# Vision tower with a routed feed-forward on one core: loading of the first images in two pieces, first routing ahead of the last output projection, last group's chain first in the routed stage

**Trace summary.** One profiled execution on the slowest core, in us unless ns is written; L12 is line 12 of the kernel. 1 busy time (PEld: TensorE's weight loads), 2 busy tenths in 40 slices (PEclk: granted clock), 3 DMA queues, 4 the chain that ended last, 5 costly groups with the idle time before them and its releaser, 6 DMA issues.

```text
span 711.2 us, 16309 instructions
## 1 busy us (share of the span) xinstructions
PE 656.7 (92%) x6477; PEld 540.0 (76%) x6477; DVE 369.4 (52%) x920; ACT 221.2 (31%) x462; POOL 197.9 (28%) x266
## 2 busy tenths in 40 slices
PE   0698999999999999999999999986898989999995
PEld 0585786886886886787788588675787978999994
DVE  0225458459548647846845844957644723232321
ACT  0315136227326325525523722531231101111110
POOL 2152105104204202410510420421613251333421
PEclk9989999999999999999999999996699979999998
DMA  7871130140031032013023000004991599999500
GB/s 177 304 215 25 46 91 2 40 123 0 29 110 23 29 88 45 29 44 88 0 74 88 0 29 2 1 31 168 376 373 64 199 380 378 379 366 344 177 12 1
DMA packets 47255, 88.02 MB, mean 124 GB/s; under 512 B 2782, under 2 KB 35071, under 8 KB 45296
## 3 DMA queue, kind: packets, MB, share of 16 engines
q1 hardware_dynamic: 42672, 76.55, 33.4%
q0 software_dynamic: 3632, 9.37, 3.9%
q10 hardware_dynamic: 912, 1.57, 0.8%
HBM read 74.89 MB, written 13.50 MB: 124 GB/s over the span
## 4 chain that ended last, share of the span: by engine, by line
PE 88%; DMA 4%; DVE 4%; issue 1%; ACT 1%; POOL 1%; ACTq 0%; DVEq 0%; POOLq 0%
PE proj L1268 36%; PE score L1268 11%; PE proj L1447 8%; PE proj L1333 8%; PE score L1283 6%; PE turn L1387 4%; PE mix L1428 3%; PE mix L1410 2%; PE score L1356 2%; PE score L1373 2%; DMA patches<-patch_rows 1%; PE turn L1294 1%; DMA slot_in<-kept_rows,row_of 1%; PE mix L1268 1%; DMA image_rows<-in_x 1%
## 5 line engine op out<-in xcount | busy, mean ns | idle before, releaser
L1268 PE MATMUL proj<-zT,qk_w 128*128 128x256 f32 x512 | 119.1, 387 | 1.2 <-ACT zT L1074 1.2
L1268 PEld LDWEIGHTS proj<-zT,qk_w 128*128 128x128 f32 x512 | 96.5, 193 | 17.0 <-issue 1.8
L1268 PE MATMUL proj<-slot_inT,stream_w 128*128 128x128 f32 x736 | 89.6, 282 | 4.4 <-DVE slot_inT L969 4.4
L1268 PEld LDWEIGHTS proj<-slot_inT,stream_w 128*128 128x128 f32 x736 | 88.6, 198 | 6.4 <-DVE slot_inT L969 5.5
L1268 PE MATMUL score<-stream_w,midT 128*128 128x256 f32 x368 | 87.8, 395 | 0.0
L1268 PEld LDWEIGHTS score<-stream_w,midT 128*128 128x128 f32 x368 | 71.5, 199 | 9.7
L1238 ACT ACTIVATE midT<-proj,b_now 128x128 f32<-128x128 f32 x92 | 26.3, 369 | 144.6 <-PE proj L1268 144.6
L509 POOL TENSOR_TENSOR fprobs<-fprobs,rsum_f 128x512 f32<-128x512 f32 x32 | 32.7, 1045 | 131.4 <-DVE rsum_f L672 131.4
L1447 PE MATMUL proj<-out_w_sb,oT 128*128 128x256 f32 x256 | 59.2, 384 | 1.6 <-ACT oT L1074 0.8
L1333 PE MATMUL proj<-v_w,zT 128*64 128x512 f32 x256 | 58.5, 598 | 0.0
L596 POOL DMA_INDIRECT tower_out<-slot_out,token_of x23 | 25.3, 1099 | 117.9 <-DVE slot_out L995 113.3
(11 more groups left out here) (191 smaller groups left out, 1054.2 us busy)
## 6 DMA issues: line engine op xcount, KB each, us to landing
stream_w<-in_L_ffn_w SPq DMA_DIRECT2D x46, 1024.0 KB, 12.1
image_rows<-in_x SPq DMA_DIRECT2D x8, 768.0 KB, 5.3
patches<-patch_rows SPq DMA_DIRECT2D x7, 768.0 KB, 4.3
features<-patches SPq DMA_DIRECT2D x14, 384.0 KB, 4.8
kept_rows<-kept SPq DMA_DIRECT2D x8, 512.0 KB, 2.9
qkv_raw<-in_L_attn_W_qkv SPq DMA_DIRECT2D x2, 1536.0 KB, 8.2
tok_w_sb<-in_L_tok_W SPq DMA_DIRECT2D x2, 768.0 KB, 11.3
out_w_sb<-in_L_attn_W_out SPq DMA_DIRECT2D x1, 1024.0 KB, 12.3
```

Source lines behind the costliest of these rows:

```text
L1268: ins = pe.matmul(out_ap, lhsT, rhs, start=(n == 0), stop=(n == len(pairs) - 1))
```

**Starting point.**

- time, median of 3 runs: 711.09 us (710.5 to 711.2)
- the profiled execution: time, span: 713.0 us, 711.2 us
- mean granted clock of TensorE: 0.966
- PE (TensorE matmul) busy: 656.7 us, 92%
- DVE (VectorE) busy: 369.4 us, 52%
- ACT (ScalarE) busy: 221.2 us, 31%
- POOL (GpSimd) busy: 197.9 us, 28%
- chain that ended last, by engine: PE 88%, DMA 4%, DVE 4%, issue 1%, ACT 1%, POOL 1%

**Reference program.**

```python
h = patches @ tok_W                                        # (32, 64, 256)

z = _layernorm(h)                                          # outer attention, 16 heads of 64
q, k, v = (z @ W_qkv).reshape(b, s, 16, 64, 3) ...
h = h + (softmax(q @ k.T / 8) @ v).reshape(b, s, 1024) @ W_out

x = _layernorm(h)                                          # the "ffn" block
hn = _layernorm(x, ln1_g, ln1_b)                           # inner attention, 16 heads of 16
q, k, v = hn @ wq + bq, hn @ wk + bk, hn @ wv + bv
x = x + (softmax(q @ k.T / 4) @ v) @ wo + bo
hn2 = _layernorm(x, ln2_g, ln2_b).reshape(-1, 256)
idx = argmax(hn2 @ gate_w + gate_b)                        # one of 8 experts for each token
y = relu(hn2 @ w1[idx] + b1[idx]) @ w2[idx] + b2[idx]      # 256 -> 1024 -> 256
out = h + x + y
```

**Patch.**

- Start: the first group's image bands come in two DMAs (64 bands, then 32), and each piece is rearranged and stored as it lands; the first half of the features waits only for the first store. The token weights are read from DRAM once and copied to the other 64 partitions from there. The second half of the first fold goes from ScalarE to VectorE, the sorting of the first query and key weights goes behind the token statistics, and TensorE gets more filler matmuls (`keep_busy`), also between the first tokens and the turning of their normed rows.
- Final part: the gate of group 6 goes into the middle of the first output projection of group 7; choice, counting and `experts_of` of the first routing run before the second output projection has been added.
- Last part: slots, places and the first table come ahead of the last group's norms, with filler matmuls around the table; then the last group's inner attention goes ahead of most of the slot tiles' work. The second routing is started after slot tile 0's down pass, and its table matmuls are interleaved with tile 3's down and tile 5's up passes. Writing of `slot_inT` and of `b1_now` goes from VectorE to ScalarE, which for tiles 2 to 6 writes both halves of `midT`. GpSimd's gathers, sums and stores are reordered to fit.

The diff, without the lists of the rings, the semaphores' declarations and code that only moves (`shifts` is three lines taken out of `slots`; `fqk_out(part, m)` is `fqk0_out` for either m; `last_turned` copies the bank `pT11` to `probsT`; `table(..., mine)` and `up_half`, `down_half` do part of what `table`, `up` and `down` did):

```diff
...
 
-            queue.wait_ge(patches_stored, 16 * (g + 1))
             for half in range(2):
+                if isinstance(g, int) and g == 0 and half == 0:
+                    queue.wait_ge(early_stored, 16)
+                else:
+                    queue.wait_ge(patches_stored, 16 * (g + 1))
...
-            load_images(0)
-            for half in range(2):
-                sync.dma_start(tok_w_sb[half * TOKENS:(half + 1) * TOKENS], tok_w.rearrange("(a p) h -> p a h", p=TOKENS))\
-                    .then_inc(tok_w_landed, 16)
+            first_images = x[0:GROUP].rearrange("b c (i r) w -> (b c i) r w", i=GRID)
+            sync.dma_start(image_rows[0:EARLY_BANDS], first_images[0:EARLY_BANDS]).then_inc(early_landed, 16)
+            sync.dma_start(image_rows[EARLY_BANDS:], first_images[EARLY_BANDS:]).then_inc(image_landed, 16)
+            sync.dma_start(tok_w_sb[0:TOKENS], tok_w.rearrange("(a p) h -> p a h", p=TOKENS)).then_inc(tok_w_landed, 16)
+            sync.wait_ge(tok_w_landed, 16)
+            sync.dma_start(tok_w_sb[TOKENS:], tok_w_sb[0:TOKENS]).then_inc(tok_w_doubled, 16)
             for k in range(KH):
...
-            base(0)
-            for r in range(2):
+            for r in range(STRIPS):
                 scale_probs("f", of_strip(r), r, last.f)
             bo_to_u(last)
-            for r in range(2, STRIPS):
-                scale_probs("f", of_strip(r), r, last.f)
-            gather(4)
-            base(1)
-            store(0)
-            gather(5)
-            base(2)
-            store(1)
-            gather(6)
-            base(3)
+            pool.wait_ge(b2_landed, 16)
+            for n in range(2):
+                base(n)
+                gather(n + ROW_BUFFERS)
             root("2", last.f)
             keep_residual(last)
-            for n in range(2, 6):
-                store(n)
-                if n < 5:
-                    base(n + 2)
-            for n in range(EARLY, EARLY + ROW_BUFFERS):
+            base(2)
+            gather(6)
+            store(0)
+            for n in range(3, 5):
+                base(n)
+                store(n - 2)
+            for n in range(EARLY, EARLY + 2):
                 gather(n)
+            for n in range(5, EARLY):
+                base(n)
+                gather(n + ROW_BUFFERS)
+                store(n - 2)
...
+            def sort_first(s):
+
+                dve.wait_ge(qkv_landed[0], 16)
+                by_kind = qkv_raw[:].rearrange("p k (m c s) -> p k s m c", m=PAIRS, s=3)
+                dve.tensor_copy(qk_w[:, 0, :, s], by_kind[:, 0, s]).then_inc(qk_sorted, 1)
...
+                if part.kind == "final":
+                    last_turned()
+                    logits_out(part)
+                    choose(part, EARLY_TILES)
+                    h2_out(part, 0)
+                    count("ranksA", EARLY_TILES)
+                    full_tiles()
+                    experts_of(0, EARLY)
+                    shifts(EARLY_TILES, True)
+                    h2_out(part, 1)
+                if n is not None:
+                    if c is not None:
+                        dve.wait_ge(h1_moved, per_group(1, c, 1))
...
+                    if c is not None:
+                        first_mixed()
+                        last_turned()
+                    if part.kind == "start":
+                        sort_first(0)
+                    normed("a", z, h1, n)
+                    if part.kind == "start":
+                        sort_first(1)
...
+            dve.wait_ge(early_landed, 16)
+            dve.tensor_copy(patch_rows[early], image_rows[early].rearrange("p r (j w) -> p j r w", j=GRID))\
+                .then_inc(early_rows_ready, 1)
+            late = slice(EARLY_BANDS, BANDS)
+            dve.wait_ge(image_landed, 16)
+            dve.tensor_copy(patch_rows[late], image_rows[late].rearrange("p r (j w) -> p j r w", j=GRID))\
+                .then_inc(patch_rows_ready, 1)
+            dve.wait_ge(consts_made, 3)
...
             for j in range(2):
                 stats("u", h2, j)
             moments("u", last.f)
-            choose(Part("final"), EARLY_TILES)
+            slots("ranksA", EARLY_TILES, EARLY, True)
+            place(EARLY_TILES, EARLY)
             normed("u", u, h2, last.f)
             dve.wait_ge(norm["u"]["out"], per_group(2, last.f, 2))
             for j in range(2):
                 stats("1", u, j)
             moments("1", last.f)
-            count("ranksA", EARLY_TILES)
+            look_up("tableA", 0, EARLY)
             normed("1", z1, u, last.f)
-            full_tiles()
-            experts_of(0, EARLY)
-            slots("ranksA", EARLY_TILES, EARLY, True)
-            place(EARLY_TILES, EARLY)
-            fqk1_out(last)
-            look_up("tableA", 0, EARLY)
             for r in range(STRIPS):
                 minus_max("f", of_strip(r), r, last, strip_ring[r], f"fs{r}", last.f)
-            rows_in(0)
-            for r in range(STRIPS):
-                row_sums("f", of_strip(r), r, last.f)
-            rows_in(1)
+                if r > 0:
+                    row_sums("f", of_strip(r - 1), r - 1, last.f)
+            row_sums("f", of_strip(STRIPS - 1), STRIPS - 1, last.f)
+            odd_image_blocks(last, ("fpT00", "fpT01"), fprobsT)
             mid_half(0)
...
             dve.wait_ge(kept_stored, per_group(16, last.f, 16))
             normed("2", z2, x2, last.f)
-            rows_in(4)
-            rows_out(2)
+            rows_out(0)
             logits_out(last)
             choose(last, TILES)
-            mid_half(4)
-            rows_in(5)
             count("ranksB", TILES)
             tiles_left()
             experts_of(EARLY, LATE)
-            rows_out(3)
-            mid_half(5)
-            rows_in(6)
+            rows_out(1)
+            shifts(TILES, False)
             slots("ranksB", TILES, LATE, False)
-            rows_out(4)
             place(TILES, LATE)
-            mid_half(6)
-            rows_out(5)
+            rows_out(2)
             look_up("tableB", EARLY, LATE)
-            rows_out(6)
-            rows_in(EARLY)
-            rows_in(EARLY + 1)
+            for n in range(3, EARLY):
+                rows_out(n)
             mid_half(EARLY)
             for n in range(EARLY, SLOT_TILES):
                 if n + 1 < SLOT_TILES:
                     mid_half(n + 1)
-                if n + 2 < SLOT_TILES:
-                    rows_in(n + 2)
...
-            store_patches(act, 0)
+            act.wait_ge(consts_made, 1)
+            act.activation(act_started[:], eps[:], ACT.Copy)
+            act.wait_ge(early_rows_ready, 1)
+            act.dma_start(bands_of[0:EARLY_BANDS], patch_rows[0:EARLY_BANDS].rearrange("p j r w -> p j (r w)"))\
+                .then_inc(early_stored, 16)
+            act.wait_ge(patch_rows_ready, 1)
+            act.dma_start(bands_of[EARLY_BANDS:], patch_rows[EARLY_BANDS:].rearrange("p j r w -> p j (r w)"))\
+                .then_inc(patches_stored, 16)
             load_features(act, 0)
             fold(Part("start"), slice(0, FOLD // 2))
...
+            def rows_in(n):
+
+                turn.wait_full(act, last, f"t{n}")
+                bank = turn.bank(last, f"t{n}")
+                for k in range(KH):
+                    ins = act.activation(slot_inT[:, k], bank[:, k * P:(k + 1) * P], ACT.Identity,
+                                         scale=column("ln2_g", k), bias=column("ln2_b", k))
...
             hnT_out(last)
-            fqk0_out(last)
+            for m in range(KH):
+                fqk_out(last, m)
             for j in range(2):
                 fv_out(last, j)
-                exps("f", of_strip(j), last, strip_ring[j], f"fs{j}", D2 ** -0.5)
-            for r in range(2, STRIPS):
+            for r in range(STRIPS):
                 exps("f", of_strip(r), last, strip_ring[r], f"fs{r}", D2 ** -0.5)
-            mid_half(0)
-            mid_half(1)
+            rows_in(0)
+            mid_half(0, 0)
             even_image_blocks(last, ("fpT00", "fpT01"), fprobsT)
+            rows_in(1)
             fo_out(last, 0)
             even_image_blocks(last, ("fpT10", "fpT11"), fprobsT)
-            mid_half(2)
+            mid_half(1, 0)
             fo_out(last, 1)
-            mid_half(3)
+            rows_in(2)
             z2T_out(last)
-            mid_half(4)
-            for n in range(5, SLOT_TILES):
-                mid_half(n)
+            for n in range(2, EARLY):
+                for half in range(2):
+                    mid_half(n, half)
+                rows_in(n + 1)
+            for n in range(EARLY, SLOT_TILES):
+                mid_half(n, 0)
+                if n + 1 < SLOT_TILES:
+                    rows_in(n + 1)
...
-                    out_proj(part, 0, at_end=None if n is None else lambda: wait_for_mix(part, 1))
+                    if part.kind == "final":
+                        turn_rows(part, "z2T", z2, norm["2"]["out"], f)
```

(155 more changed lines are left out.)

344 lines of the change are left out of this document (142 added, 202 removed).

**Predicted.** TensorE was taken to bound the kernel for most of the span, with gains only where it waits: 711 - 8 (start) - 9 (end) = 694 us, range 687 to 702 us.

**Outcome.** The edit saved 1.1% of the run time.

The changed kernel takes 703.37 us (703.03 to 705.31, 4 runs), the kernel before 711.14 us beside it: ratio 0.9888, 95% interval 0.9854 to 0.9922. Run again on another chip, the changed kernel took 704.96 us against 710.9 us: ratio 0.9928, 0.9901 to 0.9954. So it is faster by 6 to 8 us, which is 1%, and not by the 17 us (2.4%) that were forecast.

What follows compares the result with a forecast made beforehand.

Steps and rivals of the forecast that it cites:

- the wait for the gathered rows: End, second bubble: from slot tile 6 out at 571.5 us to gathered rows landing at 582.4 us, 11 us to hide.
- 4 us of new waits: End: the last group's attention has less matmul work between its steps, estimated to cost 4 us.
- some 20 us: End: with the last group's chain first, the second routing starts some 20 us earlier and hides behind tiles 3 to 6.
- no gain beyond 1 us: Logits to first up pass, 478.7 to 507.8 us: gate, choice, counting leave; slots and places precede norms; at most 1 us gained.
- The start, forecast as 8 us: Store, fold, other savings and a fuller clock before and in the first projections together win 8 us.
- the store: Start: storing the patches, 8.28 us before, takes 3.5 us less with two thirds of the images stored early.
- the fold: Start: the fold, 2.99 us before, takes 1.5 us less when shared by two engines.
- 1 us elsewhere: Start: 1 us less in the transfer chain outside store and fold.
- requested only when the features have landed: Start: the attention weights' late request, with the same bytes moving, keeps the win from exceeding 8 us.
- The clock in the start: First projections: granted clock of 0.78 for 15 us; the fillers should give back about 2 us.
- 9 us for the end: End: hiding the gathered rows' wait, less new waits, with small clock and logits-stretch gains, wins about 9 us.
- The rival that the forecast named: Last group's chain waits 15 us, ScalarE delays up passes, start gains nothing: 713 us; chance of slower 0.04.

**Why the prediction was wrong.**

**The main cause of the gain.** The kernel gained 6 to 8 us mainly because TensorE, from slot tile 0's up pass to slot tile 7's, no longer waits: it stood idle for 6.0, 6.0 and 8.9 us there in three traces of the old end and for 0.2 us in each of three traces of the new end. The same matmuls also took 3.7 us less on the mean, at a higher clock, so that this stretch fell from a mean of 75.6 us to 65.2 us. Another 1.8 us came behind it, since slot tile 7's up pass ran at a fallen clock before (5.47 us instead of 3.57 us). That makes 12.2 us. They are 7.5 us around the rows gathered for the second routing (5.7 us ahead of slot tile 7's up pass and the 1.8 us in it), 3.9 us of other waits (for a slot tile's turned rows, for the last group's normed rows and for its softmax) and about 0.9 us of clock. TensorE from slot tile 0's up pass to slot tile 7's, first before, then after (the length in us; busy time of TensorE, its weight loads, VectorE, ScalarE and GpSimd; granted clock, DMA share, GB/s):

```profile
507.77:583.76 75.99, 70.01 (x487) 63.30 (x487) 36.92 (x115) 12.34 (x38) 28.06 (x31) 0.91 0.74 261
```

```profile
509.96:575.70 65.74, 65.51 (x488) 61.09 (x489) 22.69 (x66) 23.99 (x80) 24.02 (x29) 0.95 0.80 285
```

**What the forecast had wrong in it.** The forecast put the wait for the gathered rows at 11 us, from 571.5 us, "when slot tile 6 is out", to 582.4 us. That step misread the chain of waits. Slot tile 5 was out then, and TensorE had the second routing's table (4.06 us) and slot tile 6's down pass (6.65 us at a fallen clock) to do; it stood bare for 1.1 us before the rows landed, or 4.0 us in a trace where the clock stayed full. What could be hidden was the difference between 12.6 us and the 6.9 us that this work takes at the full clock: 5.7 us. From the 11 us the forecast took 4 us of new waits between the slot tiles and the last group's attention; there were 3.9 us fewer instead. Gate and second table came 15 us earlier, where "some 20 us" were said, and that was enough. The forecast's sum for this part, 11 - 4 + 1 = 8 us, was 4 us too small for the 12.2 us measured, and it came so near only because the two errors partly cancel.

The early gather is needed: with the first gathers of the second routing moved back behind the store of slot tile 5, the changed kernel took 717.31 us instead of 703.37 (704.96 in a repeat), as TensorE stood idle for 9.2 us. The loss is larger than what the gather cost in the old order, since in the new one no table and no down pass is left to fill the wait. No run changed the other waits by themselves; their 3.9 us are read from traces.

**The step that failed most: the stretch ahead of slot tile 0.** The forecast said "no gain beyond 1 us" for the way from the last group's logits to the first up pass, counted 1 us of gain and gave no cost to moving gate and choice ahead of the last output projection. Measured from the last group's value projections to slot tile 0's up pass, the old order takes 53.5 to 55.5 us and the new one 60.2 to 63.0 us: about 7 us lost. Two places show it.

The gate in the middle of the first output projection needs the normed rows there. TensorE now waits for them, which it did not before (its waits up to the output projection's end are 2.5 us instead of 1.1 us), and the matmuls of the gate and the ranks, 1.4 us, stand ahead of the output projection's end instead of behind it. Together this stretch is 3.1 us longer in every trace with the new end. What TensorE did and waited for there, in the kernel after:

```profile
466.77 0.41 PE L1335 MATMUL turn<-identity,kept 128*128 128x128 f32 x2 [0.92 <-DVE kept L671]
...
469.42 0.95 PE L1309 MATMUL mix<-gate_w_sb,hnT 128*128 128x8 f32 x8
...
473.38 0.47 PE L1529 MATMUL score<-chosen,so_far 128*128 128x112 f32 x2
```

Slots and places of the first routing (5.1 us of VectorE, 479.96 to 485.04 us) ran beside the query and key projections before; now they stand ahead of the norms. And the look-up of the table stands in VectorE's program ahead of the last normed rows, so the table's matmuls and the fillers around them lie on the way to the attention. VectorE, kernel after (last bracket: idle time before it and what ended it):

```profile
486.60 0.15 DVE L665 BATCH_NORM_AGGREGATE moments<-stats 128x2 f32<-128x6 f32 x1
489.31 0.17 DVE L859 TENSOR_SCALAR r_token<-score 128x7 f32<-128x7 f32 x1 [2.56 <-PE score L1636]
...
489.99 0.41 DVE L671 TENSOR_SCALAR z<-u,moments,rstd 128x256 f32<-128x256 f32 x1
```

In the second trace of the same kernel the clock fell in just these table matmuls, and the wait was 5.05 us:

```profile
489.70 0.17 DVE L859 TENSOR_SCALAR r_token<-score 128x7 f32<-128x7 f32 x1 [5.05 <-PE score L1636]
```

The normed rows are turned 12.8 us after the output projection's end (478.39 to 491.18 us) instead of 6.8 us (477.89 to 484.65 us); before, then after:

```profile
484.65 1.10 PE turn L1294 x4
```

```profile
491.18 0.87 PE turn L1335 x4
```

Part of it comes back, as the table no longer stands between the projections and the scores. Then the softmax takes its own toll: VectorE's row sums stand between its maxima, so its last difference is out 7.0 us after the first maximum instead of 5.3 us, and slot tile 0's rows, now ScalarE's, wait behind the last exponential. TensorE stands 8.0 us bare there. These parts are read from traces; no run put them back one by one.

**The start, forecast as 8 us, was 1 to 5 us.** Seven traces give 4.3 us; the old kernel with the new start alone took 710.05 us, 0.9 us less than the kernel before. The single terms came as forecast: the store 3.5 us (4.81 instead of 8.28 us), the fold 1.4 us where 1.5 us were said, the first image load 1.2 us where "1 us elsewhere" was said. What failed is the step from them to the first projections. The features then took 7.72 us instead of 5.36 us, beside the copy of the token weights, so that they landed 2.3 us earlier. And behind them the chain changed. The attention weights, requested when the features have landed, came at 31.9 us. By then the tokens' normed rows were already being turned; ScalarE copied its share of the weights first and had the turned rows out at 34.1 us, and GpSimd's sorting of the key weights, 3.18 us beside VectorE's copies, ended at 35.1 us. The fixed gain at the first projections is 2 us (35.19 and 34.66 us in two traces, 37.16 and 36.89 us before). In the kernel before, the same sorting by GpSimd had run beside the tokens' norm and held up VectorE there: of the two equal steps (401 and 1625 ns) the first took 1.6 us, on the way to the first projections.

```profile
L656 DVE TENSOR_SCALAR z<-h,moments_a,rstd_a x2: 401/1013/1625, 33.8 to 35.3; 128x256 f32<-128x256 f32 x2
```

The forecast did name the gate of the attention weights ("requested only when the features have landed"), and took no price for it. Requesting the weights right behind the token weights is no way out: that kernel took 713.91 us, with the features 18.23 us on the way.

**The clock in the start gave about 2 us, as forecast, but not in every execution.** The first 64 projection matmuls took 16.17 and 16.81 us in the kernel before, at a clock of 0.77 to 0.78 in the window from 35 to 50 us, and 14.08 us in both traces of the changed kernel; without the fillers ahead of them 16.79 us. Another two traces with the same start and the same fillers show 15.77 us. In the next token matmuls the clock fell in some traces and not in others (6.93 and 5.38 us in two traces of the same changed kernel), though TensorE had stood idle for the same 2.0 us, in two pieces of 0.8 and 1.2 us, shortly before in both.

**The sum.** Forecast: 8 us for the start and 9 us for the end. By the traces: 4.3 us for the start; for the end 12.2 us won behind slot tile 0 less 7.2 us lost ahead of it, 5.0 us. Together 9 us, where the medians say 6 to 8 us. The largest part of the miss is the 7 us ahead of slot tile 0, which had no term in the sum; the next is the start. The rival that the forecast named (the last group's chain, nearly bare, waits 15 us instead of 4) came nearest to this: its price was about 7 us, and it was paid ahead of slot tile 0 and not between the slot tiles.

**What to carry to other kernels.**

A transfer in the chain of waits is not idle time of the engine that you want to fill: look at what that engine itself did in the same microseconds (here 10.7 us of work and 1.1 us of waiting) before you price the transfer. When an order of work hides a late wait, price the stretch where the moved work now stands alone: 12 us were won behind the first slot tile and 7 us given back ahead of it, where by the traces small VectorE steps that had run beside matmuls came to stand in front of them. An engine's program that waits for a side result (a table) ahead of the main one (the norm) puts the side result, and the fillers around it, on the path. And when a start-up chain is shortened, look at once for the transfer that was just behind it: here the weights that were requested by the same event.

**What was not expected of the hardware.**

- GpSimd's copy of 128x1024 float32 takes 1.52 to 1.58 us in five traces and 2.24 to 3.70 us in six others, where VectorE copies weights in SBUF at the same time; in the changed kernel 3.18 us, about its own 1.58 us and the two copies of 0.89 us. In the second trace of that kernel VectorE lost too, one copy taking 2.22 us beside GpSimd's 2.26 us. And in the kernel before it was VectorE alone that lost: with GpSimd's copy running from 33.73 to 35.26 us, the norm's step for the first tokens took 1.63 us, where it takes 0.41 us in the kernel after. The Trainium skill, "SBUF — State Buffer", section "SBUF: two separate sides", calls the port pair that both share "an exclusive lock, not a bandwidth split", held for a whole instruction; these numbers agree, as the one that loses takes about its own time and what was left of the other's.
- With nothing requested behind the attention weights, their wait ended nearly 3 us after almost all bytes were in (29 to 31.9 us), with the DMA engines otherwise idle (0.34 busy from 28 to 32 us, 0.11 from 29 to 32 us). The Trainium skill, "DMA: Bandwidth & Descriptors", section on why a DMA increments its semaphore by 16, says that the engines of one transfer finish independently and that only the full count means that all has landed. The trickle at the end agrees with that, but no run here shows which engine or which bytes were last.
- The granted clock falls in some executions of one kernel and not in others at the same place. The second group's 48 token matmuls took 5.38 us in five of the eleven traces and 6.83 to 7.07 us in the other six. One trace of each kernel gave the start 2.5 us; with seven it came to 4.3 us.
